# Layer norm of keys and values: centred weights in place of centred rows, scale and offset moved behind the sum

## What was changed

The key and value weights are centred once per head at the start (`centre`), so that their products come out with mean zero; the rows are no longer centred. Each tile is only scaled by the reciprocal deviation, straight from PSUM. Each head's product is formed with a column of ones beside the keys, and a second product has ones in the place of the values, so that three sums come out: values by keys, the values' sums, and the keys' sums. The layer norms' scale and offset are applied once, in `fold`. The loads of `wq` and `woT` move from `fold` to the start, into buffers of their own.

```diff
--- before.py
+++ after.py
@@ -648,14 +648,18 @@
         p_kv = ps(st, "p_kv", [128, 512])
         p_op = ps(st, "p_op", [128, 512])
         wkv = sb(st, "wkv", [128, 2, 2 * D])
-        lng = sb(st, "lng", [128, 2, HD])
-        lnb = sb(st, "lnb", [128, 2, HD])
+        lnk = sb(st, "lnk", [128, 2, HD])
+        lnv = sb(st, "lnv", [128, 2])
+        wq = sb(st, "wq", [128, 2, D])
+        wo = sb(st, "woT", [128, 2, D])
         xc = sb(st, "edge_xc", [128, 2, P])
-        cen = sb(st, "cen", [128, 2 * D])
+        wmean = sb(st, "wmean", [128, 16])
         sq = sb(st, "sq", [128, 2 * D])
-        kvg = sb(st, "kvg", [128, 2 * D])
-        hs = sb(st, "hs", [128, 3, 8])
-        kacc = sb(st, "kacc", [128, D])
+        kvg = sb(st, "kvg", [128, 8, HD + 1])
+        hs = sb(st, "hs", [128, 2, 8])
+        kacc = sb(st, "kacc", [128, 2, 2, HD + 1])
+        kpart = sb(st, "kpart", [128, 2, 2, HD])
+        mid = sb(st, "kv_mid", [128, 2 * D])
         kvT = sb(st, "kvT", [128, 2, 128])
         eps = sb(st, "eps3", [128, 1])
 
@@ -743,9 +747,14 @@
             for name, c in (("wkT", 0), ("wvT", 1)):
                 sp.dma_start(wkv[:, :, c * D:(c + 1) * D], a[name].rearrange("(k p) n -> p k n", p=128)
                              ).then_inc(s_kw, 16)
-            for k, name in enumerate(("L0_mix_ln_k", "L0_mix_ln_v")):
-                sp.dma_start(lng[:, k, :], a[name + "_g"].unsqueeze(0).to_broadcast([128, HD])).then_inc(s_kw, 16)
-                sp.dma_start(lnb[:, k, :], a[name + "_b"].unsqueeze(0).to_broadcast([128, HD])).then_inc(s_kw, 16)
+            for k, name in enumerate(("_g", "_b")):
+                sp.dma_start(lnk[:, k, :], a["L0_mix_ln_k" + name].unsqueeze(0).to_broadcast([128, HD])
+                             ).then_inc(s_kw2, 16)
+                for h in range(2):
+                    sp.dma_start(lnv[h * HD:(h + 1) * HD, k:k + 1], a["L0_mix_ln_v" + name].unsqueeze(1)
+                                 ).then_inc(s_kw2, 16)
+            sp.dma_start(wq[:, :, :], a["L0_mix_wq"].rearrange("(k p) n -> p k n", p=128)).then_inc(s_kw2, 16)
+            sp.dma_start(wo[:, :, :], a["woT"].rearrange("(k p) n -> p k n", p=128)).then_inc(s_kw2, 16)
             sp.wait_ge(s_flag, 11)
             spread_out(key, tabs.key)
 
@@ -813,9 +822,10 @@
         def _(dve):
             V = nc.vector
             V.memset(eps[:, :], EPS).then_inc(s_kc0, 1)
-            V.memset(kacc[:, :], 0.0).then_inc(s_kc0, 1)
+            V.memset(kacc[:, :, :, :], 0.0).then_inc(s_kc0, 1)
             V.memset(kvT[:, :, :], 0.0).then_inc(s_kc0, 1)
-            dve.wait_ge(s_kc0, 3)
+            V.memset(kvg[:, :, :], 1.0).then_inc(s_kc0, 1)
+            dve.wait_ge(s_kc0, 4)
             dve.sem_inc(s_pair, 1)
 
             def indices(i, b):
@@ -884,50 +894,58 @@
 
             link = chain_at(dve, s_kc)
 
+            def centre():
+                w8 = wkv[:, :, :].rearrange("p k (g d) -> p (k g) d", d=HD)
+                dve.wait_ge(s_kw, 16 * 2)
+                flink(V.tensor_reduce(wmean[:, :], w8, AXX, ALU.add))
+                flink(V.tensor_scalar_mul(wmean[:, :], wmean[:, :], 1.0 / HD))
+                flink(V.tensor_tensor(w8, w8, wmean[:, :].unsqueeze(2).to_broadcast([128, 16, HD]), ALU.subtract))
+
             def gather_kv(t, c):
                 kv8 = p_kv[0:P, :].rearrange("p (g d) -> p g d", d=HD)
-                cen8 = cen[0:P, :].rearrange("p (g d) -> p g d", d=HD)
-                kv4 = kvg[0:P, :].rearrange("p (w h d) -> p w h d", w=2, h=H)
-
-                def wide(v):
-                    return v.unsqueeze(2).to_broadcast([P, 8, HD])
-                if c == 1:
-                    dve.wait_ge(s_kp, t + 1)
-                    link(8 * t + 1, V.tensor_reduce(hs[0:P, 0, :], kv8, AXX, ALU.add))
-                    link(8 * t + 2, V.tensor_scalar_mul(hs[0:P, 0, :], hs[0:P, 0, :], 1.0 / HD))
-                    V.tensor_tensor(cen8, kv8, wide(hs[0:P, 0, :]), ALU.subtract).then_inc(s_kc, 1)
                 if c == 2:
                     dve.wait_ge(s_ksq, t + 1)
-                    link(8 * t + 4, V.tensor_reduce(hs[0:P, 1, :], sq[0:P, :].rearrange("p (g d) -> p g d", d=HD),
+                    link(3 * t + 1, V.tensor_reduce(hs[0:P, 0, :], sq[0:P, :].rearrange("p (g d) -> p g d", d=HD),
                                                     AXX, ALU.add))
                 if c == 2.5:
                     dve.wait_ge(s_kstd, t + 1)
-                    link(8 * t + 5, V.reciprocal(hs[0:P, 2, :], hs[0:P, 2, :]))
-                    link(8 * t + 6, V.tensor_tensor(kvg[0:P, :].rearrange("p (g d) -> p g d", d=HD), cen8,
-                                                    wide(hs[0:P, 2, :]), ALU.mult))
-                if c == 3:
-                    if not past(t, 1):
-                        dve.wait_ge(s_kw, 16 * 6)
-                    link(8 * t + 7, V.tensor_tensor(kv4, kv4, lng[0:P, :, :].unsqueeze(2).to_broadcast([P, 2, H, HD]),
-                                                    ALU.mult))
-                    V.tensor_tensor(kv4, kv4, lnb[0:P, :, :].unsqueeze(2).to_broadcast([P, 2, H, HD]),
-                                    ALU.add).then_inc(s_kc, 1)
+                    link(3 * t + 2, V.reciprocal(hs[0:P, 1, :], hs[0:P, 1, :]))
+                    V.tensor_tensor(kvg[0:P, :, 0:HD], kv8, hs[0:P, 1, :].unsqueeze(2).to_broadcast([P, 8, HD]),
+                                    ALU.mult).then_inc(s_kc, 1)
                 if c == 0 and past(t, 1):
                     dve.wait_ge(s_ks, t)
                     if past(t, 2):
                         dve.wait_ge(s_free, t - 1)
-                    V.tensor_tensor(kacc[:, :], kacc[:, :], p_kv[:, 0:D], ALU.add).then_inc(s_free, 1)
+                    V.tensor_tensor(kacc[:, :, :, :], kacc[:, :, :, :],
+                                    p_kv[:, 0:4 * (HD + 1)].rearrange("p (g k d) -> p g k d", g=2, k=2), ALU.add
+                                    ).then_inc(s_free, 1)
 
             def fold():
                 gather_kv(TT, 0)
                 dve.wait_ge(s_free, TT)
+                dve.wait_ge(s_kw2, 16 * 8)
+                gk, bk = (lnk[:, k, :].unsqueeze(1) for k in range(2))
+                V.tensor_tensor(kpart[:, :, 0, :], kacc[:, :, 0, 0:HD], gk.to_broadcast([128, 2, HD]), ALU.mult
+                                ).then_inc(s_kT, 1)
+                V.tensor_tensor(kpart[:, :, 1, :], kacc[:, :, 1, 0:HD], gk.to_broadcast([128, 2, HD]), ALU.mult
+                                ).then_inc(s_kT, 1)
+                dve.wait_ge(s_kT, 2)
                 for hp in range(2):
-                    for h in range(2):
-                        r = slice(h * HD, (h + 1) * HD)
-                        V.tensor_scalar_mul(kvT[r, hp, r], kacc[r, hp * 128 + h * HD:hp * 128 + (h + 1) * HD],
-                                            1.0 / N).then_inc(s_kT, 1)
+                    V.scalar_tensor_tensor(kpart[:, hp, 0, :], lnk[:, 1, :], kacc[:, hp, 0, HD:HD + 1],
+                                           kpart[:, hp, 0, :], ALU.mult, ALU.add).then_inc(s_kT, 1)
+                V.scalar_tensor_tensor(kpart[:, :, 1, :], bk.to_broadcast([128, 2, HD]), float(N), kpart[:, :, 1, :],
+                                       ALU.mult, ALU.add).then_inc(s_kT, 1)
+                dve.wait_ge(s_kT, 5)
+                V.tensor_scalar(kpart[:, :, 0, :], kpart[:, :, 0, :], lnv[:, 0:1], 1.0 / N, ALU.mult, ALU.mult
+                                ).then_inc(s_kT, 1)
+                V.tensor_scalar(kpart[:, :, 1, :], kpart[:, :, 1, :], lnv[:, 1:2], 1.0 / N, ALU.mult, ALU.mult
+                                ).then_inc(s_kT, 1)
+                dve.wait_ge(s_kT, 7)
+                for h in range(2):
+                    r = slice(h * HD, (h + 1) * HD)
+                    V.tensor_tensor(kvT[r, :, r], kpart[r, :, 0, :], kpart[r, :, 1, :], ALU.add).then_inc(s_kT, 1)
                 dve.wait_ge(s_fold, 1)
-                V.tensor_copy(cen[:, :], p_kv[:, :]).then_inc(s_free, 1)
+                V.tensor_copy(mid[:, :], p_kv[:, :]).then_inc(s_free, 1)
                 dve.wait_ge(s_fold, 2)
                 V.tensor_copy(wkv[:, :, D:2 * D], p_kv[:, :].rearrange("p (k n) -> p k n", k=2)).then_inc(s_free, 1)
 
@@ -982,6 +1000,7 @@
                                          accum_out=tot[:, 0:1]))
             flink(V.scalar_tensor_tensor(same[:, :], dstf[:, 0:NT], 0.0, dstf[:, CAP:FLAT], ALU.add, ALU.is_equal,
                                          accum_out=tot[:, 1:2]))
+            centre()
             windows(dve, step, gather_kv, fold, use_kv, (part, shifts))
             dve.wait_ge(s_chk, NQ)
             dve.wait_ge(s_pair, 1 + PARTS * (CAP + 1))
@@ -1002,7 +1021,7 @@
         @block.scalar
         def _(act):
             S = nc.scalar
-            act.wait_ge(s_kc0, 3)
+            act.wait_ge(s_kc0, 4)
 
             def relu(i, c):
                 q = WQ * i + c
@@ -1031,21 +1050,19 @@
                 if c == 0:
```

(39 more changed lines are left out.)

## The computation

```python
xn = _layernorm(x, axis=-1)                     # (6250, 256)
q, k, v = (split_heads(xn @ w.T) for w in (wq, wk, wv))   # 4 heads of 64
def _layer_norm(x, g, b):                       # per head, over its 64 elements
    mu = mean(x); var = mean(square(x - mu))
    return (x - mu) * rsqrt(var + 1e-5) * g + b
k = _layer_norm(k, ln_k_g, ln_k_b)
v = _layer_norm(v, ln_v_g, ln_v_b)
kv = einsum('bhsd,bhse->bhde', k, v) / S        # S = 6250
ga = einsum('bhsd,bhde->bhse', q, kv)
return ga.reshape(B, S, 256) @ wo.T + bo
```

## Baseline

| what | value |
|---|---|
| time, median of 3 runs (range) | 3165.32 us (3162.05 to 3166.07) |
| profiled execution: time, span | 3164.82 us, 3163.1 us |
| PE busy (share of the span) | 2263.0 us (72%) |
| VectorE (DVE) busy | 2200.0 us (70%) |
| ScalarE (ACT) busy | 1298.8 us (41%) |
| GpSimd (POOL) busy | 1841.4 us (58%) |
| granted TensorE clock, mean | 0.811 of full |

### Profiler output for the unedited kernel

One profiled execution on the slowest core, in us unless ns is written; L12 is line 12 of the kernel. 1 busy time (PEld: TensorE's weight loads), 2 busy tenths in 40 slices (PEclk: granted clock), 3 DMA queues, 4 the chain that ended last, 5 costly groups with the idle time before them and its releaser, 6 DMA issues. The chain is left out here.

```text
span 3163.1 us, 50163 instructions
## 1 busy us (share of the span) xinstructions
PE 2263.0 (72%) x12124; PEld 897.9 (28%) x12124; DVE 2200.0 (70%) x4346; ACT 1298.8 (41%) x1771; POOL 1841.4 (58%) x1971
## 2 busy tenths in 40 slices
PE   2994676766777776666666666666665894999997
PEld 1441111111111111111111111111111773666575
DVE  4785888989889878878778777766665565223222
ACT  1652444444444444434444444444443331333322
POOL 2533766666677766757777777777775342122322
PEclk7997766677676777768878888878887897999999
DMA  7657888888888888878898888988986763122420
GB/s 176 198 183 209 255 249 246 249 248 249 249 245 252 249 249 248 249 218 276 274 274 276 276 275 275 275 275 272 276 273 186 229 193 91 56 75 92 94 55 1
DMA packets 274887, 679.48 MB, mean 215 GB/s; under 512 B 75305, under 2 KB 112364, under 8 KB 274443
## 3 DMA queue, kind: packets, MB, share of 16 engines
q0 software_dynamic: 139360, 500.09, 52.5%
q1 hardware_dynamic: 116122, 172.42, 18.3%
q10 hardware_dynamic: 19336, 6.16, 0.8%
HBM read 593.03 MB, written 91.44 MB: 216 GB/s over the span
## 5 line engine op out<-in xcount | busy, mean ns | idle before, releaser
L777 POOL DMA_INDIRECT gb<-gtab,gidx x1616 | 1546.0, 957 | 628.4 <-issue 468.2
L1012 ACT ACTIVATE gb<-gb 128x1024 f32<-128x1024 f32 x808 | 853.9, 1057 | 1193.8 <-DVE gb L851 1161.2
L851 DVE TENSOR_TENSOR gb<-gb,p_bc 128x1024 f32<-128x1024 f32 x808 | 948.6, 1215 | 233.9 <-DMA gb<-gtab,gidx 219.3
L1080 PE MATMUL p_bc<-win,hotT 32*128 32x512 bf16 x4848 | 429.7, 467 | 633.4 <-DVE gb L851 606.2
L1094 PE MATMUL p_win<-gb,edge_hot 128*32 128x512 f32 x3232 | 619.2, 850 | 51.1 <-ACT gb L1012 47.7
L1080 PEld LDWEIGHTS p_bc<-win,hotT 32*128 32x128 bf16 x4848 | 99.7, 101 | 1090.5 <-DVE gb L851 946.7
L860 DVE SCALAR_TENSOR_TENSOR equal<-gb,p_op 128x512 bf16<-128x512 int16 x404 | 273.7, 677 | 0.0
L1765 POOL DMA_INDIRECT out<-y,slot_out x64 | 66.0, 1032 | 341.6 <-DVE y L1852 325.4
L1895 PE MATMUL p_y<-w,hT 128*128 128x256 f32 x1024 | 222.4, 379 | 0.7 <-ACT hT L1783 0.7
L1883 PE MATMUL p_hid<-tokT,w 128*128 128x512 f32 (+1 forms) x512 | 211.1, 573 | 0.9 <-DVE tokT L1821 0.9
L1895 PEld LDWEIGHTS p_y<-w,hT 128*128 128x128 f32 x1024 | 193.9, 190 | 27.5 <-ACT hT L1783 1.5
(11 more groups left out here) (253 smaller groups left out, 2339.8 us busy)
## 6 DMA issues: line engine op xcount, KB each, us to landing
win<-wtab SPq DMA_DIRECT2D x404, 96.0 KB
gb<-gtab,gidx POOLq DMA_INDIRECT x1616
msum<-wres SPq DMA_DIRECT2D x388, 64.0 KB
wtab<-ws SPq DMA_DIRECT2D x50, 336.0 KB
w<-in_L_ffn_w SPq DMA_DIRECT2D x16, 1024.0 KB, 6.9
rows<-relrows SPq DMA_DIRECT2D x404, 32.0 KB
gtab<-gs SPq DMA_DIRECT2D x50, 224.0 KB
nparts<-msum SPq DMA_DIRECT2D x50, 224.0 KB
```

The source lines that it names most:

```text
L777: pool.indirect_dma_start(gb[:, c, s, :], None, tabs.gather, bass.IndirectOffsetOnAxis(gidx[:, b, s, c:c + 1], 0)).then_inc(s_g[c], 16)
L851: V.tensor_tensor(gb[:, c, u, 0:2 * D], gb[:, c, u, 0:2 * D], p_bc[:, u, :], ALU.add).then_inc(s_add, 1)
L1012: S.activation(gb[:, c, u, 0:2 * D], gb[:, c, u, 0:2 * D], ACT.Relu).then_inc(s_relu, 1)
L1080: last = T.matmul(p_bc[:, u, :], hotT[strip, b, c * 128:(c + 1) * 128], win[strip, b, k, :], start=(k == 0), stop=(k == 2))
```

## Measured

Faster: a run takes 3.5% less time than it did.

The kernel after takes 3053.39 us (median of 4 runs, 3053.34 to 3056.11) against 3164.57 us: ratio 0.9652, 95% interval 0.9635 to 0.9668. The profiled execution took 3053.34 us with a span of 3051.6 us; the mean granted TensorE clock went from 0.811 to 0.864.

A forecast was written before the change was run, and what follows sets the result against it. The prediction took the in-order chain TensorE, VectorE, ScalarE to bound the first half; 3.0 us removed against 3.2 us of products partly in waits gave net 1.6 us per window, 77 us over 48 windows: 3088 us, 8 in 10 between 3062 and 3132.

The forecast's parts named there:

- the direction: Whole kernel: the change was predicted to make it faster, chance 0.88; the same 0.05, slower 0.07.
- the floor: Second half of the edge phase: GpSimd paced by its own issue, 160 gathers per 200 us, 20.0 us per window.
- VectorE falls from 180 to 168 us busy between the two stretches and the pace stays, so VectorE's sum is not the bound: First half, windows with and without pair counting: both last 22.1 us, so VectorE's total work was ruled out as limit.
- the chain from TensorE to VectorE to ScalarE: First 50 windows: in-order chain, and back, said to hold windows at 22.1 us instead of GpSimd's 20.0 us.
- its bracket: Wait sums over 27 windows, 61.0, 54.3 and 19.2 us, listed after the waits of GpSimd, TensorE and VectorE.
- all 3.0 us of removed VectorE work: Per first-half window: reduce, scaling, subtraction, gain and offset leave VectorE, four wide operations of 0.69 us and a small one.
- the products, sized at 3.2 us: TensorE per window: eight 64x65 products replace two of 128x128, 16 records at about 0.2 us, partly in former waiting time.
- the windows' sum: First half: net 1.6 us expected per window, to about 20.4 us, over 48 windows 77 us.
- near nothing: Fold loses a load wait and gains small operations, centring costs some us at the start: together almost no effect.
- the other side: Small loads and products take 0.4 us each, 6.4 us; TensorE's chain grows 0.5 us a window, about 3190 us; slower 0.07.

## Afterwards

### Why the direction was right and the range missed

**The main cause.** VectorE's own program was full in two thirds of the first half, in the windows in which it also counts pairs. There, from 600 to 1000 us, it worked 359.4 of 400 us; it spent 35.3 us in short waits, of which only 4.0 us were for TensorE and none for gathered rows. The change takes four operations of 0.69 us and a small one, 3.0 us, out of each window, and these windows fell from 22.24 to 19.98 us: 74.5 of the 111.5 us. With four operations of that size, whose results nothing reads, added to the changed kernel, these windows were back at 22.05 us and the kernel at 3132.7 us. TensorE's clock was not the reason: with two useless products added to the kernel before it rose from 0.70 to 0.84 in these windows, and they still took 21.91 us.

**The second cause.** In the 16 windows without pair counting, which fell from 21.86 to 19.86 us, 32.0 us in all, VectorE had room and waited 2.5 us at a time for the product of keys and values (p_kv). The pace was a chain: TensorE's work up to p_kv, in the window looked at with a granted clock of 0.64 on the mean and so mostly at 0.50 (the level of 1.2 GHz), then three VectorE operations that centre the rows, then VectorE's next add. Shortening either link was enough for most of the gain. With nothing changed but two useless products of 128x256 in the time in which TensorE waits for the finished keys and values, the mean clock of these windows rose from 0.74 to 0.86, they took 20.21 us and the kernel 3129.2 us, 1.3% less than the 3169.9 us beside it. With only the centring moved to the weights the clock stayed at 0.74 and they took 20.30 us. The change does both, and how the 32.0 us divide between the two was not measured. The Trainium skill, "TensorE: Matmul & The Clock Gate", under "What's actually happening", says that the throttled state is the default and that activity releases it; the means of this case agree, 0.74 without the useless products and 0.86 with them.

**Each half alone.** Centring by the weights alone gave 3103.8 us, moving scale and offset alone 3066.2 us. Their gains, taken against the 3169.9 us that the kernel before took beside them, add up to 169.8 us, more than the change brought. Both together reach the pace of GpSimd's gathers, 20.0 us per window, and nothing beyond it counts.

**Right: the floor and the direction.** It was said that the second half's 20.0 us is GpSimd's own pace and that the first half would come near it. It reached it: 160 gathers per 200 us in both halves.

**Wrong: "VectorE falls from 180 to 168 us busy between the two stretches and the pace stays, so VectorE's sum is not the bound".** This is the step of the reasoning that failed. The pace was alike, 22.2 and 21.9 us, but for two different reasons: with pair counting VectorE was full, without it the chain through TensorE and p_kv took the room. Busy time alone, without the 31.3 us in 400 of waits inside VectorE's own chains, hid how full it was. The forecast named instead the chain from TensorE to VectorE to ScalarE (in its bracket the sums of TensorE's and GpSimd's waits stand in the wrong order: 54.3 us are GpSimd's, 61.0 us TensorE's). It counted all 3.0 us of removed VectorE work as links of that chain. With pair counting the work counted for another reason, since a full program gives back every operation wherever it stands; that this part of the sum held there was luck.

**Wrong: the products, sized at 3.2 us.** This is the term that put the number off. The forecast took off 3.0 us and set against it 16 narrow records at 0.2 us in place of four wide ones of 0.43 us, partly in what had been a wait, and so came to 1.6 us. Measured, the 16 narrow records kept TensorE busy for 1.05 us per window and the wide ones before for 1.11 us, so nothing was added. A narrow record lasts 0.30 us, but records overlap, and the row that the forecast was read from shows it: 36 wide records of 0.426 us are 15.3 us in a row, and TensorE was busy with them for 10.0 us. The Trainium skill, "TensorEngine Tiling (Array Packing)", under "When to Use Tiling", gives a left operand of 64 free columns twofold column tiling; here 16 records of 0.30 us, 4.8 us in a row, fit into 1.05 us, but no run shows how much of that is column tiling, since wide records overlap too. Without this term the net gain would have reached the floor's 2.1 us, and the windows' sum about 100 us in place of 77 us, by estimate; 106.5 us were measured. Of the 34.6 us between the forecast and the measured time, 29.5 us lie in the windows and 5.1 us in the next point.

**Wrong: the fold and the start "near nothing".** From the last add into kacc to the end 4.7 us were gained, the start gave 0.4 us. In the kernel before TensorE's products waited 9.3 us for the fold's loads, in the kernel after 4.4 us for VectorE's small operations. With two of the loads put back the changed kernel took 3055.4 us against 3053.4 us.

**Not seen: the other side.** That the small loads and products would lengthen the chain through TensorE by 0.5 us a window did not happen, since they took no more of TensorE's time than the wide ones.

### What to carry to other kernels

Add an in-order engine's waits inside its own chains to its busy time before calling it free: 90% busy was 98% full here. An equal pace in two stretches doesn't show that one limit holds in both; look at what the engine waits for in each. When a change clears the way to another engine's fixed pace, take that pace as the likeliest case, since here each part of the change alone already brought a window within 1.1 us of it.

### What the runs showed of the hardware that was not expected

More TensorE work made the kernel faster: with 1.6 us of useless products per window (17.9 us in the 11 windows from 1060 to 1280 us) the kernel took 3129.2 us, against 3169.9 us without them. The product that carries the sums of one window over to the next stands behind them. Per record, in ten windows without pair counting, it took in the kernel before:

```profile
L1101 PE MATMUL p_win<-wres,shift 128*128 128x512 f32 x20 | 17.7, 979 | 0.0
```

and with the useless products:

```profile
L1101 PE MATMUL p_win<-wres,shift 128*128 128x512 f32 x20 | 11.3, 645 | 0.0
```

0.98 us became 0.65 us with operands of the same shape. A higher mean clock alone is no gain, however: with pair counting it rose from 0.70 to 0.84 and the window lost only 0.33 us, because VectorE was full.
